# Head of a small transformer kernel reordered, its first seam regrouped, and activation tables loaded at two more seams

## The edit

The change edits the order of work and adds work to ScalarE's program. In the head, half of the transfers of x are issued from ScalarE's queue rather than all from SyncE's. `pick` is made right after the group sums. The spread of the norms uses four PSUM banks rather than two; TensorE spreads two groups in the head and two within step 0, and VectorE multiplies one group in the head and three within step 0. ScalarE computes a one-column Exp after the last root of the head, and makes the high part of L1's weights in step 0. At the seam of L0 and L1, TensorE transposes L1's first input after the first part of step 8; ScalarE and VectorE split it right after "tkc" and "ctxm" of that step; VectorE carries L1 through (1, "qk") before L0's remaining output work; GpSimd makes L1's third input before its last L0 step. The GpSimd pipeline of L1 and L3 peels four steps rather than two. At the seam of the first feed-forward and L3, ScalarE computes a one-column Exp after the last Gelu; at the seam of L3 and the second feed-forward, a one-column Gelu after the last Exp.

```diff
@@ -232,8 +233,10 @@
...
                 z, a, k, f, b, g = (x.tensor(pe) for x in (l0, l1, l2, f2, l3, f3))
+                until(z, (half, "mo"))
+                pe.wait_ge(s0["kexp"], half)
+                until(a, (0, "xt"))
                 until(z, half)
-                pe.wait_ge(s0["kexp"], half)
                 until(a, 0)
@@ -305,7 +308,7 @@
...
                 z, a, k, f, b, g = (x.scalar(act) for x in (l0, l1, l2, f2, l3, f3))
-                until(z, half)
+                until(z, (half, "tkc"))
                 act.wait_ge(s0["c_in"], 32)
@@ -321,17 +324,23 @@
...
                 until(b, 0)
+                until(f, (NC - 1, NB - 1))
+                nc.scalar.activation(spare[:, :], zero1[:, :], ACT.Exp)
                 finish(f)
...
                 until(g, "hi")
+                until(b, half + 1)
+                nc.scalar.activation(spare[:, :], zero1[:, :], ACT.Gelu)
                 finish(b)
...
                 z, a, k, f, b, g = (x.vector(dve) for x in (l0, l1, l2, f2, l3, f3))
-                until(z, half)
+                until(z, (half, "ctxm"))
                 until(a, 0)
+                until(z, (half + 1, "moc"))
+                until(a, (1, "qk"))
                 finish(z)
@@ -379,6 +388,8 @@
...
                 until(a, 1)
+                until(z, half)
+                until(a, 2)
                 finish(z)
@@ -474,16 +485,19 @@
...
     KF2 = psum[:, 6:8, 0:N]
+    SPREAD = [bank[4], bank[5], bank[2], bank[3]]
     QV4 = psum[:, 0:2, :].rearrange("p k (j c) -> p (k j) c", j=TB)
...
 
+    def features(eng, i, half):
+        eng.dma_start(xf[rows(half), 2 * i:2 * i + 2, :],
+                      x_feat.rearrange("c (i h) n -> c i h n", h=2)[:, 2 * i:2 * i + 2, half, :]).then_inc(x_in[i], 16)
+
     def sync(sp):
         for i in range(GROUPS):
-            for half in range(2):
-                sp.dma_start(xf[rows(half), 2 * i:2 * i + 2, :],
-                             x_feat.rearrange("c (i h) n -> c i h n", h=2)[:, 2 * i:2 * i + 2, half, :]).then_inc(x_in[i], 16)
+            features(sp, i, 0)
         sp.dma_start(con[:, 0:CON_FIRST], consts[:, 0:CON_FIRST]).then_inc(w0_in, 16)
@@ -512,16 +526,18 @@
...
 
-        pe.wait_ge(gn, 12)
-        for s in range(GROUPS):
-            need(pe, xn_done, s - 1)
+        def spread_roots(s):
             for u in range(2):
...
                     row = ident[:, 2 * i + half:2 * i + half + 1].to_broadcast([P, C])
-                    last = nc.tensor.matmul(bank[4 + s % 2][rows(half), u * N:(u + 1) * N], row, nri[:, :],
+                    last = nc.tensor.matmul(SPREAD[s][rows(half), u * N:(u + 1) * N], row, nri[:, :],
                                             start=True, stop=True)
             last.then_inc(spread, 1)
+
+        pe.wait_ge(gn, 12)
+        spread_roots(0)
+        spread_roots(1)
         pe.wait_ge(w0, 4)
@@ -535,6 +551,7 @@
...
             if live(s - 1, PAIRS):
+                pe.wait_ge(xn_done, GROUPS)
                 pe.wait_ge(s_["kexp"], s)
@@ -563,6 +580,9 @@
...
                 last.then_inc(s_["qv"], 1)
+            if s == 0:
+                spread_roots(2)
+                spread_roots(3)
             if live(s - 1, PAIRS):
@@ -591,6 +611,8 @@
...
     def scalar(act):
+        for i in range(GROUPS):
+            features(act, i, 1)
         act.wait_ge(gn, 8)
@@ -600,8 +622,8 @@
...
         nc.scalar.activation(nrm[:, :], bank[2][0:B, 0:N], ACT.Sqrt).then_inc(roots, 1)
-        act.wait_ge(w_in, 32)
-        nc.scalar.copy(w_hl[:, L0_COLS:L1_COLS], w_raw[:, L0_COLS:L1_COLS]).then_inc(w_hi, 1)
+        act.wait_ge(gn, 10)
+        nc.scalar.activation(spare[:, :], neg_half[:, 0:1], ACT.Exp)
         yield "head"
@@ -611,6 +633,7 @@
...
                 nc.scalar.copy(ekm[q][:, :], EKM).then_inc(s_["tkc"], 1)
+                yield s, "tkc"
             if live(s, PAIRS):
@@ -630,6 +653,9 @@
...
                 nc.scalar.copy(vv[p][:, :, :], QV4[:, :, HID0:2 * HID0]).then_inc(s_["vc"], 1)
+                if isinstance(s, int) and s == 0:
+                    act.wait_ge(w_in, 32)
+                    nc.scalar.copy(w_hl[:, L0_COLS:L1_COLS], w_raw[:, L0_COLS:L1_COLS]).then_inc(w_hi, 1)
                 high = ds(L1_COLS + s * PIECE, PIECE)
@@ -649,6 +675,12 @@
...
         nc.vector.tensor_tensor(gsum[:, :], gst[:, :, 1], gst[:, :, 4], ALU.add).then_inc(gn, 1)
+        dve.wait_ge(w0_in, 80)
+        dve.wait_ge(consts_set, 5)
+        for half in range(2):
+            last = nc.vector.tensor_scalar(pick[rows(half), half:half + 2 * B - 1], cst("pick")[rows(half), :], 2.0, None,
+                                           ALU.mult)
+        last.then_inc(picks, 1)
         dve.wait_ge(gn_mm, 1)
@@ -669,12 +701,6 @@
...
         dve.wait_ge(gn, 10)
-        dve.wait_ge(w0_in, 80)
-        dve.wait_ge(consts_set, 5)
-        for half in range(2):
-            last = nc.vector.tensor_scalar(pick[rows(half), half:half + 2 * B - 1], cst("pick")[rows(half), :], 2.0, None,
-                                           ALU.mult)
-        last.then_inc(picks, 1)
         for s in range(GROUPS):
@@ -691,10 +717,13 @@
...
         nc.vector.reciprocal(nri[0:B, :], nrm[:, :]).then_inc(gn, 1)
-        for s in range(GROUPS):
+
+        def unit_columns(s):
             xp = xf[:, 2 * s:2 * s + 2, :].rearrange("p b n -> p (b n)")
             dve.wait_ge(spread, s + 1)
-            nc.vector.tensor_tensor(xp, xp, bank[4 + s % 2], ALU.mult).then_inc(xn_done, 1)
+            nc.vector.tensor_tensor(xp, xp, SPREAD[s], ALU.mult).then_inc(xn_done, 1)
+
+        unit_columns(0)
         dve.wait_ge(w0, 3)
@@ -714,6 +743,7 @@
...
                                                op0=ALU.mult, op1=ALU.mult).then_inc(s_["moc"], 1)
+                yield s, "moc"
             if live(s - 1, PAIRS):
@@ -738,11 +768,15 @@
...
                     .then_inc(s_["qsub"], 1)
+                if isinstance(s, int) and s == 0:
+                    for i in range(1, GROUPS):
+                        unit_columns(i)
             if live(s - 1, PAIRS):
...
                                         cst("heads").unsqueeze(1).to_broadcast([P, 2, P]), ALU.mult).then_inc(s_["ctxm"], 1)
+                yield s, "ctxm"
             if live(s - 2, PAIRS):
@@ -1058,7 +1092,7 @@
...
             yield s
-        yield from walk(pool, 2, PAIRS, PAIRS, step)
+        yield from walk(pool, 4, PAIRS, PAIRS, step)
     return Phase(tensor, scalar, vector, gpsimd)
```

More of the change, by code:

```diff
@@ L176, in build @@
         zero1 = sb("zero1", [P, 1])
+        spare = sb("spare", [P, 1])
         def W(name, a=0, b=None):
@@ L196, in build @@
         l0, s0 = phase_first(nc, early, sem, psum, T, w_hl, par, con, sel, vm, neg_half, euler, zero1, w_raw,
-                             prm, cst, x_feat, x_tok, weights, small, consts, vmem)
+                             prm, cst, x_feat, x_tok, weights, small, consts, vmem, spare)
         early.close()
@@ L409, in phase_first @@
 def phase_first(nc, sb, sem, psum, T, w_hl, par, con, sel, vm, neg_half, euler, zero1, w_raw,
-                prm, cst, x_feat, x_tok, weights, small, consts, vmem):
+                prm, cst, x_feat, x_tok, weights, small, consts, vmem, spare):
     bank = [psum[:, i, :] for i in range(8)]
```

## The program it belongs to

```python
x = x + _L0_conv_ref(_gn(x), L0_conv_g1, L0_conv_w_qkv, L0_conv_mem_kv, L0_conv_w_out, L0_conv_b_out, L0_conv_g2)
x = _L1_conv_ref(x, L1_conv_w_qk, L1_conv_w_v, L1_conv_gamma)
t = _to_tokens(x)
t = t + _L2_attn_ref(_ln_t(t), L2_attn_Wq, L2_attn_Wk, L2_attn_Wv, L2_attn_Wo)
t = t + _L2_ffn_ref(_ln_t(t), ...)
t = t + _L3_attn_ref(_ln_t(t), L3_attn_Wq, L3_attn_bq, L3_attn_Wk, L3_attn_bk, L3_attn_Wv, L3_attn_bv)
t = t + _L3_ffn_ref(_ln_t(t), ...)
x = _from_tokens(t, x)
# in L0: q = softmax(q, over channels) * scale; k = softmax(k, over positions and memory)
# context = k v^T; out = w_out (context q) + b_out; then _rmsnorm(out, g2)
```

## Baseline

| | before |
|---|---|
| median of 3 runs | 753.44 us (751.25 to 755.92) |
| profiled execution | 754.04 us, its span 752.2 us |
| mean granted TensorE clock | 0.966 |
| TensorE matmul busy | 698.1 us (93%) |
| ScalarE busy | 500.6 us (67%) |
| VectorE busy | 479.8 us (64%) |
| GpSimd busy | 213.3 us (28%) |

### Profiler output for the unedited kernel

How to read it: one execution, slowest core, us unless ns; L and a number is a source line. 1 busy time by engine, 2 the same in 40 slices (tenths; PEclk the granted TensorE clock), 3 DMA queues, 4 the chain that set the end, 5 groups by cost and what they waited for, 6 DMA issues and landing times.

```text
span 752.2 us, 14064 instructions
## 1 busy us (share of the span) xinstructions
PE 698.1 (93%) x4100; PEld 434.6 (58%) x4100; DVE 479.8 (64%) x1517; ACT 500.6 (67%) x1276; POOL 213.3 (28%) x381
## 2 busy tenths in 40 slices
PE   2699789989999999998999999997997999999997
PEld 1377679956666666655445554544887455455543
DVE  4589658868787787774555555546797455555543
ACT  1367447768888888876676666664665666666664
POOL 0138730033534435452222221133242111212200
PEclk9899959989999999999999999999999999999999
DMA  7600000000000000000000000000000000000000
GB/s 209 176 1 1 1 1 2 0 1 2 0 0 0 1 0 0 0 1 2 0 1 0 1 0 0 1 1 0 1 0 1 1 9 7 9 7 7 1 8 14
DMA packets 3398, 8.85 MB, mean 12 GB/s; under 512 B 404, under 2 KB 2840, under 8 KB 2968
## 3 DMA queue, kind: packets, MB, share of 16 engines
q1 hardware_dynamic: 3352, 8.29, 4.1%
HBM read 7.24 MB, written 1.05 MB: 11 GB/s over the span
## 4 chain that ended last, share of the span: by engine, by line
PE 81%; DVE 9%; ACT 4%; DMA 3%; issue 2%; SPq 1%; POOL 0%; ACTq 0%; DVEq 0%; POOLq 0%
PE psum L1440 17%; PE psum L1429 10%; PE psum L1129 9%; PE psum L1430 8%; PE psum L1142 8%; DMA w_raw<-weights 3%; PE psum L1424 2%; PE psum L1448 2%; PE psum L1116 2%; PE psum L899 2%; PE psum L947 2%; DVE sa_sm L997 2%; PE psum L572 1%; PE psum L1180 1%; PE psum L907 1%
## 5 line engine op out<-in xcount | busy, mean ns | idle before, releaser
L1509 ACT ACTIVATE ff_h<-psum,par 128x512 f32<-128x512 f32 x256 | 174.3, 688 | 107.4 <-PE psum L1430 105.8
L1440 PE MATMUL psum<-ff_h,par 128*64 128x512 f32 x512 | 138.4, 619 | 0.1
L1216 ACT ACTIVATE l_pr<-psum,l_nm 128x256 f32<-128x256 f32 x256 | 118.2, 480 | 17.6 <-DVE l_nm L1248 17.5
L1429 PE MATMUL psum<-ff_xh,w_hl 128*128 128x512 f32 x256 | 114.6, 448 | 1.7 <-DVE T L1027 1.2
L1430 PE MATMUL psum<-ff_xl,w_hl 128*128 128x512 f32 x256 | 101.5, 397 | 0.0
L1429 PEld LDWEIGHTS psum<-ff_xh,w_hl 128*128 128x128 f32 x256 | 48.4, 189 | 74.3 <-ACT ff_h L1509 66.0
L1606 DVE TENSOR_TENSOR ff_part<-psum,ff_yb 128x512 f32<-128x512 f32 x48 | 33.2, 691 | 91.1 <-ACT ff_yb L1499 90.7
L1245 DVE TENSOR_REDUCE l_sm<-psum 128x4 f32<-128x1024 f32 x64 | 78.2, 1222 | 20.3 <-PE psum L1129 19.3
L1129 PE MATMUL psum<-l_kk,l_qq 64*128 64x256 f32 x512 | 74.2, 409 | 2.0 <-ACT l_pr L1216 2.0
L1672 POOL TENSOR_TENSOR ff_ex<-euler,ff_dm 128x4 f32<-128x4 f32 x16 | 16.1, 1007 | 195.4 <-DVE ff_dm L1537 195.4
L1142 PE MATMUL psum<-l_pr,l_wz 128*64 128x256 f32 x512 | 69.3, 391 | 0.6 <-POOL l_wz L1307 0.6
(11 more groups left out here) (222 smaller groups left out, 1351.2 us busy)
## 6 DMA issues: line engine op xcount, KB each, us to landing
w_raw<-weights SPq DMA_DIRECT2D x2, 1508.0 KB, 16.4
par<-small SPq DMA_DIRECT2D x1, 1213.5 KB, 23.0
xf<-x_feat SPq DMA_DIRECT2D x8, 128.0 KB, 3.0
T<-x_tok SPq DMA_DIRECT2D x1, 1024.0 KB, 6.2
out<-T SPq DMA_DIRECT2D x8, 128.0 KB, 1.9
con<-consts SPq DMA_DIRECT2D x1, 292.0 KB, 19.8
con<-consts SPq DMA_DIRECT2D x1, 207.5 KB
w_raw<-weights SPq DMA_DIRECT2D x2, 96.0 KB
```

Of the source, the lines that this page charges most:

```text
L1216: last = nc.scalar.activation(pr[c][:, u, :], unit(c % 2, u), ACT.Exp, bias=nm[c][:, u:u + 1], scale=SCALE, accum_out=z[c][:, u:u + 1])
L1429: nc.tensor.matmul(HP[i % 2], w, xh[p][:, :], start=True, stop=False)
L1440: nc.tensor.matmul(Y[g % 2][u * C:(u + 1) * C, :], w2[:, b * C:(b + 1) * C], f["h"][(2 * m + u) % 4][:, :], start=(m % HB == 0), stop=(m % ...
L1509: nc.scalar.activation(f["h"][j % 4][:, :], HP[j % 2], ACT.Gelu, bias=b1[:, block_of(j):block_of(j) + 1]).then_inc(s_["gelu"], 1)
```

## Timing with the edit

Run time went down by 1.3%.

The median went from 754.68 us (751.25 to 757.19, 4 runs) to 745.63 us (743.65 to 746.98, 4 runs): a ratio of 0.9874, 95% interval 0.9837 to 0.9910, or about 9 us. The profiled execution took 745.89 us, its span 744.1 us, mean granted TensorE clock 0.973 against 0.966.

The account below looks back on a forecast made before the run. TensorE was taken to bound most of the span, but a chain through several engines where the change acts. Terms 5 + 4 + 1 + 1.3 = 11.3 us off 753.4 gave 742 us, range 735 to 749.

Parts of the forecast that it names:

- The head's transfers: Head: with four transfers of x issued by ScalarE, the first statistics matmul's weights and constants leave earlier; 2 us.
- The head's wait for weights and table load ahead of the first Exp: Head: ScalarE's wait for L1's weights, cast and table load delay the first Exp behind its bias; 2.6 us go.
- The early release of step 0: Head: releasing step 0 after one of four multiplies would give 2 us, but step 1's transposes and ScalarE still wait; uncounted.
- The head's sum of 5 us: Head: the total counted for its parts in the forecast, 5 us.
- The first seam: Seam of L0 and L1: second projection some 4 us earlier; a denser seam may shorten TensorE's half-clock stretch, 1 us.
- The Exp load: Seam before L3: the Exp table load at 524.43 goes into an idle stretch; 1.3 us.
- The Gelu load: Seam behind L3: the load at 578 is off the path, since TensorE waits for VectorE's output there; 0.
- The rival: First seam: longer half-clock stretch or late L0 closing outputs give back 5 us and more: 755; no chance of its own.

## Review

### Why the prediction was right, and where its steps missed

The forecast was 742 us, from 735 to 749, and faster; the kernel took 745.63 us, 9 us less than before. The main cause of the gain is the front of the kernel, in two parts. The reordered head alone made it 0.70% faster (interval 0.48 to 0.91%, 5.3 us): TensorE's wait for the first Exp shrinks from 4.50 to 0.70 us, and its clock from 35 to 40 us is 1.00 instead of 0.56. The regrouped first seam alone made it 0.36% faster (0.09 to 0.63%, 2.7 us): L1's second projection starts 4.5 us sooner, 0.3 of which it had on entry. All of the lead in the trace, 10.0 us, is there when L1's first output matmul starts, 112 us into the span of before.

*The head's transfers, counted at 2 us: missed.* The argument was that four transfers fewer in SyncE's queue bring the weights and constants 2.6 us forward. They were issued that much sooner, but the first statistics matmul, which waits for them, started at 10.38 us in the mean of four profiles with the split (9.72 to 11.04), against 10.65 in six without: 0.3 us. With all eight transfers back on SyncE the kernel took 745.77 us, the same within the noise. What the step left out is that the transfers behind them, one of 1 MB and two of 1.5 MB, come forward too. From 8 to 10 us the DMA engines were 0.79 busy before the change and 1.11 after it, and the last transfer that the matmul waits for took 5.3 us to land instead of 2.3. That the full DMA engines held it up is read from the trace; no run kept the later transfers back. The Trainium skill, "DMA: Bandwidth & Descriptors", section "Issuing engines are not separate DMA queues", has transfers of all issuing engines run on the same 16 DMA engines, so that a second issuing engine saves only the time to initiate them. These profiles agree.

*The head's wait for weights and table load ahead of the first Exp, 2.6 us: right in place, wrong as a term by itself.* The Exp has two conditions that run in parallel, its bias from VectorE and ScalarE being free, and the later one decides. Before, ScalarE was the later one, by 2.6 us. With ScalarE's part alone (the table loaded early, the weights' high part made later) the kernel took 753.52 us against 754.45 (ratio 0.9988, interval 0.9963 to 1.0012, so at most 2.8 us gained). In its profile TensorE ran partly at half clock ahead of the Exp, the bias came at 31.5 us and ScalarE waited for it. With the early release of step 0 alone it took 756.59 us (ratio 1.0010, 0.9982 to 1.0038): the bias was there at 26.9, and ScalarE was busy until 31.9. Together they bring the Exp to 27.0 us in the profile where TensorE keeps its full clock and to 27.9 to 30.0 in the four where it doesn't.

*The early release of step 0, counted at nothing: missed.* The forecast saw 2 us in it and took them back, since ScalarE and the transposes of step 1 would still wait. But its work fills TensorE's wait. Neither part alone closes that wait (1.96 us left with ScalarE's part, 5.01 with the release); both do, and the half-clock stretch behind it goes as well. The head's sum of 5 us came out right, by 5.3, and that is luck: the 2 us of the transfers did not come, and the release and the clock, which were not in the sum, stood in for them.

*The first seam, 4 us for the projection and 1 us for the clock: the 4 right where they act, the 1 not shown, the sum too large at the end.* With the seam alone the second projection started at 93.9 us instead of 98.4, and the first output matmul 5.8 us early. For the clock no gain can be told from chance. Around this seam TensorE ran 20.5 us at half clock in the profile of before, but 13.6 to 13.7 in four other profiles with the seam as before, and 6.8 to 13.7 in the five with it regrouped (added up from windows of one us). And the kernel with the seam alone gained 2.7 us (0.7 to 4.8), as its lead shrank from 5.8 to 3.5 us. The step that failed is that each microsecond off the seam "should reach the end, because the steps behind it are full". Full steps keep a lead, but the later seams have gaps, and there the clock takes a share that differs from one execution to the next. With the seam alone and with the head alone TensorE ran 13.6 us at half clock from 480 to 573 us of before, where the kernel before ran 10.2, and 1.1 and 1.3 us of lead went there. With the head and the seam but no moved tables it ran 10.2, and nothing was lost up to the end.

*The Exp load, 1.3 us: missed.* The load did leave its place, and the first Exp of L3 follows its bias after 0.1 us instead of 1.4. Little of that reaches TensorE. From the first feed-forward's first closing matmul to L3's last score matmul the three profiles with both loads moved gain 0.6 to 0.7 us of lead, and the one of the whole change without them 0.2, all four with 10.2 to 10.3 us at half clock: about half a us. In the time it doesn't show. The whole change with both loads left where they were took 744.44 us (ratio 0.9863, interval 0.9822 to 0.9904), no more than with them moved (0.9874), though these intervals would hide 1.3 us. The two moved loads alone made the kernel 0.60% slower (0.24 to 0.97%), much of it by four executions of ten at 761 to 763 us.

*The Gelu load, counted at nothing:* what was lost came around it, but not by it as far as the traces show. The lead shrank by 1.4, 2.2 and 2.5 us between L3's last score matmul and its last output matmul in the three profiles with both loads moved, and by at most 0.1 in those of the six kernels that left the Gelu load in its place. TensorE was slow there: between 564 and 568 us it had 0.50 granted clock with both loads moved and 1.00 with neither. But the clock had fallen 2.1 to 2.6 us before the Gelu load started, and it fell too, for about 3 us and without loss of lead, in the profile with the Exp load alone moved. All four profiles with the Exp load moved have this fall and none of the six others has; why is open.

*The rival* (a longer half-clock stretch at the first seam, 755 us) did not come at that seam, where no stretch was longer than before; longer ones showed at the later seams. Its 755 was not added up either: giving back 5 of the 11.3 us makes 747. Of the 11.3 us forecast, 2.3 are missing: the seam's term was too large by 2.3 (2.7 measured alone for 5 forecast), the tables' 1.3 came to nothing or less, and the parts together gained about 1 us more than one by one, which the intervals allow to be nothing.

### What to carry to other kernels

Where two waits end at the same instruction, the later one decides, and removing it is worth no more than its distance to the other: ask for each what arrives next if it goes, and count what the engine behind them does meanwhile. Before counting a transfer as earlier because it is issued earlier, ask what else is issued earlier with it, and whether the DMA engines have room for both: here they went from 0.79 to 1.11 busy. A lead of a few microseconds can be paid partly back at a later gap, where TensorE's clock drops in one execution and not in the next: 1.1 to 2.5 us here. So compare several profiles, and one of unchanged code among them, before giving a reason for a difference of 1 or 2 us.

### What the runs showed of the hardware

The same instructions in the same head ran at different clocks from one execution to another. From 25 to 30 us one kernel had a granted clock of 1.00 and another, with an identical head, 0.70. The spread of the norms took 2.08 us to reach VectorE in the second, at 0.52 from 24.6 to 26.6 us, and 1.19 us in the first, at 1.00 from 23.2 to 24.4 us. Over five profiles with both halves of the head the lead at the entry of the first seam was 3.6 to 6.6 us, as wide a range as the whole seam part was worth. It is not all clock: the constants let the first statistics matmul start at 9.72 to 11.04 us, and this can move the lead by 1.3 us. The Trainium skill, "TensorE: Matmul & The Clock Gate", section "Part 1: The HAM clock gate (the "warmup" mystery)", says that the number of matmuls that run at the slow clock varies between runs of one kernel; these profiles agree.

After a wait TensorE's clock was often at half for some microseconds: with an idle stretch of 4.50 us ahead of 33.42 us it had 0.56 from 35 to 40 us, and with one of 0.70 us it had 1.00. It is not the wait alone: behind the idle stretch of some 2 us ahead of the spread, the same head had half clock in four profiles and full clock in one.

A table load on ScalarE took 1.28 us everywhere, wherever it stood; the Exp behind it started at once.
